# First attention of a decoder layer: probabilities divided by their sums on GpSimd before the transposes, values as the stationary operand, output written already turned

## What was changed

After the exponentials, GpSimd adds the two halves of each row of 64 probabilities, then the halves of the 32 sums (`fold32`, `fold16`); VectorE reduces the 16 that are left (`sumA`) and inverts; GpSimd multiplies all probabilities by the result (`probN`), and these go into the transposes. `mix_A` has the values (32 columns) as the stationary operand and the turned probabilities (64 columns) as the moving one, 16 matmuls in place of 32; its output is the transposed attention output, each of the four 32-partition quarters of a bank taking one group of heads. The columns of ones, the normalisation of the output, its transposes and their waits are gone; ScalarE copies `mix_A`'s result straight into `oTA`. Masks and both halves of the scores are one step. All tables of PSUM banks and all engines' lists are new: the three stages are interleaved from early on, so that the feed-forward part of tile 0 comes about when the first attention of tile 6 does. Some waits that others imply are dropped, two constant tiles share memory with `hr`, and a few loads move in their queues. The core of the diff (each list is left out but for the matmuls of `hold_clock`, 142 at the end before and 86 after):

```diff
-        vA, vB = ring("vA", [P, NB, NP, VW]), ring("vB", [P, NP, 2, NB, D + 1])
+        vA, vB = ring("vA", [P, NB, NP, 2 * D]), ring("vB", [P, NP, 2, NB, D + 1])
         negmax = ring("negmax", [P, H])
         scA, probA = ring("scA", [P, PC, CC * P]), ring("probA", [P, PC, CC * P])
         expB, probB = ring("expB", [P, PC, CC * P]), ring("probB", [P, PC, CC * P])
         probT = ring("probT", [P, PC, CC, NB, S])
-        rsumA, rsumB = ring("rsumA", [P, NP, 2]), ring("rsumB", [P, NP, 2])
-        onA, onB = ring("onA", [P, NP, 2, D]), ring("onB", [P, NB, NP, D])
+        rsumA, rsumB = ring("rsumA", [P, H]), ring("rsumB", [P, NP, 2])
+        onB = ring("onB", [P, NB, NP, D])
+        fold32, fold16 = ring("fold32", [P, H, 32]), ring("fold16", [P, H, 16])
+        sumA, probN = ring("sumA", [P, H]), ring("probN", [P, H, S])
         oTA, oTB = ring("oTA", [P, CC, P]), ring("oTB", [P, CC, P])
         yD, uD = ring("yD", [P, C]), ring("uD", [P, C])
         amax, xmul, sx, sx2 = ring("amax", [P, 2]), ring("xmul", [P, 1]), ring("sx", [P, 2]), ring("sx2", [P, 1])
...
+            def do_fold32_0(n):
+                pool.wait_ge(sems["expA0_done"], n + 1)
+                pool.tensor_tensor(fold32(n)[:, 0:8], exp_rows(n)[:, 0:8, 0:32], exp_rows(n)[:, 0:8, 32:64], ALU.add)\
+                    .then_inc(sems["fold32_0_done"], 1)
+
+            def do_fold16_0(n):
+                pool.wait_ge(sems["fold32_0_done"], n + 1)
+                pool.tensor_tensor(fold16(n)[:, 0:8], fold32(n)[:, 0:8, 0:16], fold32(n)[:, 0:8, 16:32], ALU.add)\
+                    .then_inc(sems["fold16_0_done"], 1)
+
+            def do_fold32_1(n):
+                pool.wait_ge(sems["expA1_done"], n + 1)
+                pool.tensor_tensor(fold32(n)[:, 8:16], exp_rows(n)[:, 8:16, 0:32], exp_rows(n)[:, 8:16, 32:64], ALU.add)\
+                    .then_inc(sems["fold32_1_done"], 1)
+
+            def do_fold16_1(n):
+                pool.wait_ge(sems["fold32_1_done"], n + 1)
+                pool.tensor_tensor(fold16(n)[:, 8:16], fold32(n)[:, 8:16, 0:16], fold32(n)[:, 8:16, 16:32], ALU.add)\
+                    .then_inc(sems["fold16_1_done"], 1)
+
+            def do_probN0(n):
+                pool.wait_ge(sems["rsumA_ready"], n + 1)
+                pool.tensor_tensor(probN(n)[:, 0:8], exp_rows(n)[:, 0:8],
+                                       rsumA(n)[:, 0:8].unsqueeze(2).broadcast_to([P, H // 2, S]), ALU.mult)\
+                    .then_inc(sems["probN0_ready"], 1)
+
+            def do_probN1(n):
+                pool.wait_ge(sems["rsumA_ready"], n + 1)
+                pool.tensor_tensor(probN(n)[:, 8:16], exp_rows(n)[:, 8:16],
+                                       rsumA(n)[:, 8:16].unsqueeze(2).broadcast_to([P, H // 2, S]), ALU.mult)\
+                    .then_inc(sems["probN1_ready"], 1)
+
...
             def do_oTA(n):
-                act.wait_ge(sems["o_t_A"], n + 1)
-                act.activation(oTA(n)[:], bank(OT_A[n], C).rearrange("p (c t) -> p c t", c=CC), ACT.Copy)\
+                act.wait_ge(sems["pvA_done"], n + 1)
+                act.activation(oTA(n)[:], bank(PV_A[n], C).rearrange("p (c t) -> p c t", c=CC), ACT.Copy)\
                     .then_inc(sems["oTA_ready"], 1)
...
             def mix_A(k, prob_t, v):
-                for n in range(NP):
+                for c in range(CC):
                     for b in range(NB):
-                        last = pe.matmul(bank(k)[b * S:(b + 1) * S, n * VW:(n + 1) * VW],
-                                         prob_t[:, n % PC, n // PC, b, :], v[:, b, n, :],
-                                         start=True, stop=True, skip_group_check=True)
+                        for r in range(PC):
+                            last = pe.matmul(bank(k)[32 * r:32 * (r + 1), (c * NB + b) * S:(c * NB + b + 1) * S],
+                                             v[:, b, c * PC + r, :], prob_t[:, r, c, b, :],
+                                             start=True, stop=True, skip_group_check=True, tile_position=(0, 32 * r))
                 return last
...
-            def do_mask(n):
-                masks(SC_A[n])
-
-            def do_scores0(n):
+            def do_scores(n):
                 pe.wait_ge(sems["kbd0_ready"], n + 1)
                 pe.wait_ge(sems["kbd1_ready"], n + 1)
                 pe.wait_ge(sems["qT_ready"], n + 1)
-                scores(SC_A[n], qT(n), kbd(n), 0, False)
-
-            def do_scores1(n):
-                scores(SC_A[n], qT(n), kbd(n), 1, False)\
-                    .then_inc(sems["scores1_done"], 1)
+                [masks(SC_A[n]), scores(SC_A[n], qT(n), kbd(n), 0, False), scores(SC_A[n], qT(n), kbd(n), 1, False)][-1]\
+                    .then_inc(sems["scores_done"], 1)
 
             def do_p_t_0(n):
-                pe.wait_ge(sems["expA0_done"], n + 1)
-                transposes(bank(PT_0[n]), probA(n)[:, 0:2].rearrange("p r w -> p (r w)"), 4, ident)\
+                pe.wait_ge(sems["probN0_ready"], n + 1)
+                transposes(bank(PT_0[n]), probN(n)[:, 0:8].rearrange("p h k -> p (h k)"), 4, ident)\
                     .then_inc(sems["p_t_0"], 1)
 
             def do_p_t_1(n):
-                pe.wait_ge(sems["expA1_done"], n + 1)
-                transposes(bank(PT_1[n]), probA(n)[:, 2:4].rearrange("p r w -> p (r w)"), 4, ident)\
+                pe.wait_ge(sems["probN1_ready"], n + 1)
+                transposes(bank(PT_1[n]), probN(n)[:, 8:16].rearrange("p h k -> p (h k)"), 4, ident)\
                     .then_inc(sems["p_t_1"], 1)
...
-            def do_o_t_A(n):
-                pe.wait_ge(sems["onA_ready"], n + 1)
-                transposes(bank(OT_A[n]), onA(n)[:].rearrange("p n h d -> p (n h d)"), CC, ident)\
-                    .then_inc(sems["o_t_A"], 1)
...
-            hold_clock(17, 6)
...
-            hold_clock(41, 6)
...
-            hold_clock(26, 6)
...
-            hold_clock(17, 6)
...
-            hold_clock(11, 6)
...
+            hold_clock(10, 4)
...
+            hold_clock(46, 7)
...
+            def do_sumA(n):
+                dve.wait_ge(sems["fold16_0_done"], n + 1)
+                dve.wait_ge(sems["fold16_1_done"], n + 1)
+                dve.tensor_reduce(sumA(n)[:], fold16(n)[:], AX.X, ALU.add)\
+                    .then_inc(sems["sumA_ready"], 1)
+
             def do_rsumA(n):
-                dve.wait_ge(sems["pvA_done"], n + 1)
-                dve.reciprocal(rsumA(n)[:], mixed_A(n)[:, :, 2 * D:VW])\
+                dve.wait_ge(sems["sumA_ready"], n + 1)
+                dve.reciprocal(rsumA(n)[:], sumA(n)[:])\
                     .then_inc(sems["rsumA_ready"], 1)
-
-            def do_onA(n):
-                dve.wait_ge(sems["rsumA_ready"], n + 1)
-                dve.tensor_tensor(onA(n)[:], mixed_A(n)[:, :, 0:2 * D].rearrange("p n (h d) -> p n h d", h=2),
-                                      rsumA(n)[:].unsqueeze(3).broadcast_to([P, NP, 2, D]), ALU.mult)\
-                    .then_inc(sems["onA_ready"], 1)
 
```

More of the change, by code:

```diff
@@ L42, in score_set @@
     return tuple(first + step * k for k in range(PC))
[L47 to L71, removed]
+XT_A = (0, 2, 0, 6, 3, 5, 1, 4, 7, 0, 4, 2, 5, 2, 7, 5)
+QK_1 = (0, 2, 0, 3, 4, 1, 6, 4, 5, 0, 3, 5, 0, 5, 6, 4)
+V_1 = (1, 1, 4, 0, 2, 6, 4, 3, 1, 3, 2, 5, 2, 4, 5, 5)
+SC_A = tuple(score_set(*k) for k in ((3, 1), (2, 1), (4, 1), (4, 1), (3, 1), (2, 1), (0, 1), (0, 1), (1, 1), (4, 1), (0, 1), (3, 1), (0, 1), (0, 1), (0, 1), (1, 1)))
+PT_0 = (1, 2, 7, 7, 3, 4, 4, 6, 3, 0, 2, 6, 5, 0, 6, 3)
@@ new lines @@
+PT_1 = (0, 0, 6, 1, 2, 5, 4, 0, 3, 5, 2, 4, 5, 7, 7, 4)
+PV_A = (3, 2, 7, 7, 3, 5, 4, 0, 3, 5, 2, 4, 4, 6, 6, 4)
+Y_A = (3, 3, 1, 7, 5, 5, 4, 0, 0, 0, 7, 4, 4, 6, 7, 2)
+XT_B = (2, 7, 2, 7, 4, 7, 5, 1, 4, 7, 2, 5, 4, 7, 2, 4)
+Q_2 = (2, 4, 2, 7, 4, 4, 0, 0, 7, 0, 7, 5, 4, 5, 0, 4)
+K_2 = (1, 6, 0, 1, 3, 0, 7, 2, 3, 6, 0, 7, 0, 3, 2, 4)
+V_2 = (3, 0, 7, 4, 2, 0, 0, 0, 3, 6, 4, 5, 7, 6, 2, 1)
+SC_B = tuple(score_set(*k) for k in ((0, 1), (3, 1), (2, 1), (0, 1), (4, 1), (4, 1), (1, 1), (4, 1), (0, 1), (0, 1), (0, 1), (0, 1), (2, 1), (3, 1), (4, 1), (0, 1)))
@@ new lines @@
+PV_B = (6, 0, 7, 5, 0, 1, 4, 7, 7, 6, 4, 6, 2, 0, 1, 7)
+OT_B = (6, 7, 7, 5, 3, 1, 4, 2, 7, 6, 4, 7, 2, 0, 1, 7)
+Y_B = (6, 7, 7, 5, 3, 1, 4, 2, 7, 6, 4, 7, 2, 0, 1, 0)
+XQT = (5, 6, 4, 2, 3, 7, 3, 6, 4, 4, 7, 0, 2, 4, 0, 6)
+UP_0 = ((0, 1), (6, 7), (6, 7), (2, 1), (1, 4), (7, 4), (0, 7), (0, 1), (5, 0), (0, 1), (6, 0), (0, 3), (0, 3), (5, 6), (7, 5), (6, 3))
+UP_1 = ((5, 2), (7, 6), (5, 2), (1, 2), (0, 3), (0, 1), (4, 5), (7, 6), (7, 6), (5, 6), (7, 1), (5, 6), (5, 6), (0, 1), (0, 1), (2, 4))
@@ L74, in decoder_layer @@
+H_T = (0, 1, 4, 1, 7, 7, 4, 7, 4, 0, 4, 7, 2, 2, 2, 4)
+DOWN = (0, 1, 4, 4, 7, 3, 4, 7, 6, 0, 4, 7, 2, 2, 2, 4)
+W_SUM = 4
+BV_T = 7
+BV_Y = 2
 def decoder_layer(nc, xs, ctxT, mask, wq1, wk1, wv1, wo1, wq2, wk2, wv2, wo2, vectors, wgu, wdn,
@@ L132, in decoder_layer @@
         fin = ring("fin", [P, C])
```

(89 more changed lines are left out.)

581 lines of the change are left out of this document (258 added, 323 removed).

## The program it belongs to

```python
# x: (32, 64, 256) f32; 16 heads of 16 columns; the change acts in the first line
x = x + attn(layernorm(x), Wq, Wk, Wv, Wo)
x = x + cross_attn(layernorm(x), ctx, mask, ...)     # 64 keys, scores clipped at +-50, layernorm of the delta
x = x + ffn(layernorm(x), w_gate_up, w_down)         # weights in three levels, activations rounded to 8 bits

def attn(x, Wq, Wk, Wv, Wo):
    q, k, v = heads(x @ Wq.T), heads(x @ Wk.T), heads(x @ Wv.T)
    att = einsum('bhqd,bhkd->bhqk', q, k) / 4        # 64 x 64 for each of 32 sequences and 16 heads
    att = softmax(where(causal, att, -inf), axis=-1)
    out = einsum('bhqk,bhkd->bhqd', att, v)
    return out.reshape(B, 64, 256) @ Wo.T
```

## Where the time went without the edit

| | |
|---|---|
| median of three runs | 309.13 us (307.77 to 309.27) |
| the profiled execution | 307.53 us, span 305.7 us |
| PE busy | 286.7 us, 94% of the span, 3813 matmuls |
| PEld busy | 230.2 us, 75% |
| DVE busy | 241.6 us, 79% |
| ACT busy | 215.3 us, 70% |
| POOL busy | 91.5 us, 30% |
| chain that ended last | PE 73%, DVE 8%, ACT 7%, DMA 5% |
| granted TensorE clock, mean | 0.994 |

### Profiler output for the unedited kernel

How to read it: one execution, slowest core, us unless ns; L and a number is a source line. 1 busy time by engine, 2 the same in 40 slices (tenths; PEclk the granted TensorE clock), 3 DMA queues, 4 the chain that set the end, 5 groups by cost and what they waited for, 6 DMA issues and landing times.

```text
span 305.7 us, 9493 instructions
## 1 busy us (share of the span) xinstructions
PE 286.7 (94%) x3813; PEld 230.2 (75%) x3832; DVE 241.6 (79%) x696; ACT 215.3 (70%) x469; POOL 91.5 (30%) x187
## 2 busy tenths in 40 slices
PE   6779999999999999999999999999999999979885
PEld 6657889778787788786878877878877768746664
DVE  2419999864665427969899789998999999999992
ACT  2517689677678787768857868879687687866364
POOL 7302033310201025710561323334454242453100
PEclk9979999999999999999999999999999999999999
DMA  7970010100000000100110000101001010000001
GB/s 231 416 283 2 1 39 10 29 19 6 32 2 2 3 19 18 36 2 19 36 38 19 18 2 19 38 22 32 19 20 36 17 38 3 18 19 19 17 3 51
DMA packets 8683, 12.67 MB, mean 41 GB/s; under 512 B 1088, under 2 KB 7232, under 8 KB 8384
## 3 DMA queue, kind: packets, MB, share of 16 engines
q1 hardware_dynamic: 7488, 10.23, 9.8%
q10 hardware_dynamic: 1152, 1.85, 1.6%
HBM read 9.97 MB, written 2.10 MB: 39 GB/s over the span
## 4 chain that ended last, share of the span: by engine, by line
PE 73%; DVE 8%; ACT 7%; DMA 5%; issue 3%; SPq 2%; POOL 1%; DVEq 0%; ACTq 0%
PE psum L616 22%; PE psum L622 15%; PE psum L628 12%; PE psum L644 6%; PE psum L669 6%; PE psum L653 5%; PE psum L661 5%; DMA xin<-in_xs 5%; ACT hr L534 2%; PE psum L635 2%; ACT hT L539 1%; SPq L198 1%; ACT expB L507 1%; ACT th L524 1%; DVE negmax L1052 1%
## 5 line engine op out<-in xcount | busy, mean ns | idle before, releaser
L1052 DVE TENSOR_REDUCE negmax<-psum 128x16 f32<-128x1024 f32 x16 | 19.5, 1219 | 17.7 <-PE psum L644 17.7
L669 PE MATMUL psum<-wgu_q,xqT 128*128 128x512 bf16 x109 | 28.3, 379 | 3.7 <-ACT xqT L518 1.9
L311 POOL TENSOR_SCALAR probB<-expB,hi_all 128x1024 f32<-128x1024 f32 x16 | 18.0, 1122 | 33.8 <-ACT expB L507 33.8
L669 PEld LDWEIGHTS psum<-wgu_q,xqT 128*128 128x128 bf16 x128 | 11.6, 98 | 12.3 <-ACT xqT L518 1.9
L534 ACT ACTIVATE hr<-hh,codedc,hsc 128x1024 f32<-128x1024 f32 x16 | 19.8, 1235 | 1.5 <-DVE hsc L1247 1.3
L306 POOL TENSOR_TENSOR x1b<-x,vectors_sb 128x256 f32<-128x256 f32 x16 | 11.7, 732 | 28.9 <-DVE x L1139 18.8
L661 PEld LDWEIGHTS psum<-vB,probB 128*64 128x64 f32 x512 | 16.2, 138 | 5.0 <-issue 2.0
L628 PE MATMUL psum<-ident,probA 128*128 128x128 f32 x128 | 19.6, 281 | 0.0
L661 PE MATMUL psum<-vB,probB 128*64 128x34 f32 x512 | 18.0, 225 | 1.5 <-POOL probB L311 1.5
L507 ACT ACTIVATE expB<-psum 128x1024 f32<-128x1024 f32 x16 | 16.4, 1027 | 4.0 <-PE psum L644 3.9
L316 POOL TENSOR_SCALAR vepsD<-mvD 128x1 f32<-128x1 f32 x16 | 5.8, 360 | 43.4 <-DVE mvD L1126 43.4
(11 more groups left out here) (153 smaller groups left out, 826.6 us busy)
## 6 DMA issues: line engine op xcount, KB each, us to landing
xin<-in_xs SPq DMA_DIRECT2D x16, 128.0 KB, 2.1
wgu_f<-in_wgu SPq DMA_DIRECT2D x1, 2048.0 KB, 14.1
out<-fin SPq DMA_DIRECT2D x16, 128.0 KB, 1.7
ctx_sb<-in_ctxT SPq DMA_DIRECT2D x14, 128.0 KB, 2.1
wdn_f<-in_wdn SPq DMA_DIRECT2D x1, 1024.0 KB, 15.9
vectors_sb<-in_vectors ACTq DMA_DIRECT2D x1, 514.5 KB, 8.1
wv<-in_wv ACTq DMA_DIRECT2D x2, 256.0 KB, 5.2
wk<-in_wk SPq DMA_DIRECT2D x2, 256.0 KB, 4.9
```

The source lines that it names most:

```text
L311: pool.tensor_scalar(probB(n)[:], expB(n)[:], hi_all[:, n:n + 1], E_LO, ALU.min, ALU.max)\
L669: last = pe.matmul(bank(k), x[:, c, :], wgu_q[:, c, f0:f0 + HALF], start=(c == 0), stop=(c == CC - 1))
L1052: dve.tensor_reduce(negmax(n)[:].rearrange("p (r m) -> p r m", r=PC), score_rows(SC_A[n]), AX.X, ALU.max, negate=True)\
```

## Forecast, written ahead of the run

The prediction took TensorE to bound the kernel where the change acts. From 309.1 us it took 15.5 for matmul time and 2 for the end, and added 3 for new waits: about 294.5; it expected 294 us, 286 to 304.

## Timing with the edit

New time over old: 0.9651, so faster.

The changed kernel took 298.72 us (median; 298.17 to 299.1) against 309.2 us in the same job: a ratio of 0.9651, 95% interval 0.9586 to 0.9716. That is 10.5 us faster, where 14.5 was the sum forecast (294 us, range 286 to 304). The profiled execution took 298.17 us, its span 296.4 us.

The account below looks back on a forecast made before the run.

Parts of the forecast that it names:

- TensorE bounds the kernel, so its time comes off one for one: First attention: TensorE busy 20.00 of 20 us, so matmul time removed shortens the run nearly one for one, barring new waits.
- 14 to 17 us of matmul time leave: First attention, 16 tiles: dropping two transposes and 16 of 32 mixing matmuls saves 0.87 to 1.08 us per tile.
- The score matmuls' 22 ns, used as the lower price: Mixing in first attention: sixteen matmuls at the packed score matmuls' 22 ns take 0.35 us, against 0.56 at 35 ns.
- VectorE trades evenly: First attention: VectorE swaps the 416 ns normalisation for a reduction of equally many elements, about even.
- GpSimd gains 82 us and stays off the bound: Between exponential and transposes: GpSimd gains 5.1 us per tile, from 91.5 to some 174 us busy, well under the span.
- new waits: Allowance of 3 us added to the time; most of GpSimd's 5 us per tile was expected to be hidden.
- 2 us from a shorter end: Last 46 us: stages mixed earlier leave less feed-forward work with little for TensorE beside it, saving 2 of 9.3 idle us.
- The strongest way to the other side, GpSimd's queue: GpSimd's queue delays inverse roots and transposes over 1.3 us per tile beyond work saved: about 314 us; slower 0.13.

## Review

### Why the prediction was right, and where its sizes were off

The main cause of the 10.5 us is matmul time taken off TensorE, which bounds the kernel: it is busy 14.5 us less (286.7 to 272.2) and idle 5.2 us more (19.0 to 24.2 of the span). With matmul time like the one that was taken out put back into the changed kernel it took 309.5 us, as much as before (309.0); without, 298.7. Two other parts of the change are each about half as large as this and cancel. The new lists save some 4.7 us: with TensorE's time put back and the GpSimd steps cut to a sixteenth of their elements the kernel took 303.7 us against 308.4, and TensorE was busy 4.6 us less in it. The added GpSimd work costs some 6 us: with its steps cut in that way, and nothing put back, the changed kernel took 292.5.

- *TensorE bounds the kernel, so its time comes off one for one.* Right: about 11.7 us of matmuls, put back, cost 10.8 us of run time with the full GpSimd work and 11.2 with the small steps, and TensorE's idle time did not grow by it (24.2 to 21.3 us). In the old order the new form of the mixing alone, 7.5 us less in its group, saved only 3.1 us; in its trace TensorE's whole busy time fell by 3.2 us, and it stood idle until 24.5 us and then went on at half of its clock. That trace is of the slowest of its executions, so how much of the saving this wait took stays open. (TensorE is not idle at the end alone, as was said: before the change it also stood idle for 6.6 us in the first 40.)
- *14 to 17 us of matmul time leave, 15.5 in the sum, since a pair of transposes and half of the mixing matmuls go.* The step that failed. The number of mixing matmuls did not change, 16 per tile in the code and 32 records in the trace before and after. What fell is the time of each record, from 18.0 / 512 = 35 ns to 10.6 / 512 = 21 ns, with a stationary operand of 32 columns rather than 64. Without the padding matmuls TensorE's busy time fell by 12.0 us rather than 15.5. The mixing gave 7.4 us by its group, where 9.1 to 12.5 were forecast. Half as many records at the old pace would have taken 0.56 us per tile; all of them at the new pace took 0.66. So the term came out near enough by luck: too few matmuls, each priced too high. The score matmuls' 22 ns, used as the lower price, was the right pace by luck too, applied to half of the records. And a term was missing: the change joins the two half steps of the scores, whose group fell by 3.4 us (14.5 to 11.1). The section "LDWEIGHTS (loading the stationary operand)" of the Trainium skill's page "TensorE: Matmul & The Clock Gate" says that a weight load takes time by its columns and not by its rows; the trace agrees in direction, with 138 ns for a load of 64 columns and 111 for 32. It does not show that the columns make the pace: the score matmuls load 64 columns too (131 ns) and go at 22 ns, and they are spread over row groups of the array, as the new mixing is over four column quarters. No run has the smaller operand without the quarters.
- *VectorE trades evenly.* Right for the step itself (416 ns out, 408 in), wrong for the engine: it got 10.0 us busier, 8.2 of it in four steps that read SBUF alone (from 352 to 537 ns in the largest case). With the small GpSimd steps VectorE's busy time was 243.5 us, near the 241.6 of before: GpSimd's work beside it made them longer. The prediction costed the two engines as if neither slowed the other.
- *GpSimd gains 82 us and stays off the bound.* It gained 73.2 us and is busy for 56% of the span, but "well under the span" was the wrong test. Its steps lie between exponential and transposes and share a queue with clips and inverse roots. The run with small steps shows the price: 6.2 us, where 3 were allowed for new waits. TensorE's idle time between 40 and 260 us was 3.4 us before, 9.2 after, and 5.0 with small steps; over the whole span it was 19.0, 24.2 and 19.0. How much of it is GpSimd's longer queue and how much the slowed VectorE was not separated.
- *2 us from a shorter end, with less of TensorE's idle time there.* The gain was larger, 4.7 us (2.5 to 5.9), and its reason was another. The end shows no less idle time: 9.0 us from 260 us on before, 10.1 after, with one wait of 4.5 us for ScalarE. In the kernel with TensorE's time put back and small GpSimd steps TensorE is idle as long as before (19.6 against 19.0 us) and busy 4.6 us less (282.1 against 286.7). So the gain has the size of matmul time that was not put back, the joined scores and the shorter padding among it, and not of waits that the order removed. No run has one of these alone.

The terms as measured are -10.8 us for the matmul time put back, -4.7 for the new lists and +5.8 for GpSimd, together -9.7, against -14.5 forecast. That they add up to nearly the -10.5 measured is no check on them, since each is a difference of neighbouring runs; the 0.8 us between is what the kernel before differed by between the measurements. The strongest way to the other side, GpSimd's queue, was the right danger, but at some 6 us where its 1.3 us per tile would be 21.

### What to carry to other kernels

Count what the code issues before pricing it by the trace: each fp32 matmul of the mixing is two records here (a transpose is one), and a count taken from records must not be set against one taken from loops. An engine that is idle for almost half of the time can still cost the run several microseconds when work is moved to it: price its steps beside what the other engine does at that moment, and look for the stretch where its queue stands between two steps of the bounding engine. And when one change holds three parts, a square of runs (one part undone, another made small, both together) shows sizes that one undone part would have hidden: here two parts of 5 to 6 us cancelled. Look then at what the bounding engine did in the run that is left: its busy and idle time told that the part taken for order came with less matmul work.

### What the runs showed of the hardware that was not expected

GpSimd and VectorE hold each other up in some of their steps on SBUF. A GpSimd multiplication of 512 elements took about 1.04 us (1.09 at most) in 30 of its 32 executions, and 2.02 in the two beside VectorE's passes over 2,048 feed-forward weights; an inverse root on one element took 1.89 us rather than 0.57 to 0.68. The other way, VectorE's quantising pass over the down weights took 2.07 us in the changed kernel and 1.22 before. It looks like waiting rather than sharing: the multiplication that began at 38.42 us kept its 1.04 us, and VectorE's `xnA`, begun 0.14 us later, took 1.05 us rather than 0.41 and ended 0.15 us behind it; the one that began at 40.65, 0.18 us behind VectorE's scaling of the weights, took 2.02, while the scaling took 1.31 against 1.27 before.

The Trainium skill's page "GPSIMD Engine Reference", section "1. Specifications", says that GpSimd shares its SBUF interfaces with VectorE and contends with its instructions in a 2-port mode or with two SBUF inputs. The trace agrees as far as it goes: the steps that grew are scalings of fp32 in SBUF and a step with two SBUF tensors (535 to 631 ns), while those that read PSUM, and statistics and reductions over one SBUF tensor, kept their length. Not every step of these kinds grew on average: `uD`, with two SBUF tensors, took 491 and 487 ns, but 0.70 us once behind a GpSimd sum that had begun first, and the scaling `xrC` fell from 400 to 376. In which mode a step ran the trace does not show.

A mixing matmul with values as a stationary operand of 32 columns and 64 moving columns went through in 21 ns per record, faster than the old one with 64 stationary and 34 moving columns in 35 ns: the moving side nearly doubled, and the time still fell. Whether the smaller stationary operand or its place in four column quarters of the array does it was not tested.
